# Late experts ordered by size, and VectorE's and ScalarE's weight pieces moved within each block

## The diff under test

- The place of an expert in the blocks is no longer its number: experts 0 to 2 keep theirs, the others stand in order of their number of blocks, the largest first. VectorE computes the order in `starts`, SyncE reads it and loads the weights of that expert. Block starts are spread so that place p begins at block 3 * (p - 2) or later.
- In the blocks VectorE makes the low halves behind the product (`mult`) and `y_factor`, not ahead of them. The scale is computed in two parts, one ahead of `a_low`, and one a block later behind it.
- In the blocks ScalarE makes its pieces (sums of squares and high halves) directly behind the Silu, two in each block, ahead of `y_high`.
- TensorE's small product for the scale stands between the two halves of the gate product.

```diff
+    FIXED = 3
+    PACE = 3
+    LARGE = 2 ** 12
...
-            def raw1(e):
+            def raw1(e, expert):
                 if e >= 2:
                     sp.wait_ge(low1_ready, KC * (e - 1))
-                sp.dma_start(stage[:, e % 2, 0:N1], w1[e]).then_inc(raw1_in[e % 2], 16)
-
-            def raw2(e):
-                sp.dma_start(stage[:, e % 2, N1:], w2[e]).then_inc(raw2_in[e % 2], 16)
+                sp.dma_start(stage[:, e % 2, 0:N1], w1[bass.ds(expert, 1)].rearrange("a p n -> (a p) n")).then_inc(raw1_in[e % 2], 16)
+
+            def raw2(e, expert):
+                sp.dma_start(stage[:, e % 2, N1:], w2[bass.ds(expert, 1)].rearrange("a p n -> (a p) n")).then_inc(raw2_in[e % 2], 16)
...
             def raw(e):
-                raw1(e)
+
+                if e == FIXED:
+                    sp.wait_ge(order_ready, 1)
+                expert = e if e < FIXED else sp.value_load(orderi[0:1, e - FIXED:e - FIXED + 1], min_val=0, max_val=E - 1)
+                raw1(e, expert)
                 sp.wait_ge(low2_ready, e - 1)
-                raw2(e)
+                raw2(e, expert)
...
+            pool.iota(weight[:, 1, 0:FIXED], [[-1, FIXED]], base=LARGE, channel_multiplier=0, allow_small_or_imprecise_dtypes=True)
+            pool.iota(weight[:, 1, FIXED:], [[-1, E - FIXED]], base=-FIXED, channel_multiplier=0, allow_small_or_imprecise_dtypes=True)
+            pool.iota(order_of[:, :], [[1, E - FIXED]], base=FIXED, channel_multiplier=0, allow_small_or_imprecise_dtypes=True)
...
-            def scale_of(e):
+            def scale_first(e):
 
                 dve.wait_ge(norm_done, e + 1)
                 b = norm_bank(e)
                 link(dve.tensor_scalar(nexp_i[:, e, :], wsum[:, e, :].bitcast(i32), 24, None, ALU.logical_shift_right))
                 dve.tensor_scalar(wscale[:, e, :].bitcast(i32), nexp_i[:, e, :], -EXP, 204.0 * EXP,
                                   ALU.mult, ALU.add).then_inc(scale_ready, 1)
-                link(dve.tensor_copy(nexp[:, e, :], nexp_i[:, e, :]))
+                mark(dve.tensor_copy(nexp[:, e, :], nexp_i[:, e, :]))
+
+            def scale_rest(e):
+
+                settle()
                 mark(dve.tensor_scalar(silu_e[:, e:e + 1].bitcast(i32), nexp[:, e, 0:1], 39.0, EXP, ALU.add, ALU.mult))
                 mark(dve.tensor_scalar(act_e[:, e:e + 1].bitcast(i32), nexp[:, e, 0:1], -EXP, 181.0 * EXP, ALU.mult, ALU.add))
                 link(dve.scalar_tensor_tensor(y_x[:, :], nexp[:, e, 0:1], 2.0, nexp[:, e, 1:2], ALU.mult, ALU.add))
                 link(dve.tensor_scalar(y_x[:, :], y_x[:, :], -81.0, 0.0, ALU.add, ALU.max))
                 link(dve.tensor_scalar(y_e[:, e, 0:1].bitcast(i32), y_x[:, :], 254.0, EXP, ALU.min, ALU.mult))
                 mark(dve.tensor_scalar(y_e[:, e, 1:2], y_e[:, e, 0:1], 1.0 / LOW, None, ALU.mult))
+
+            def scale_of(e):
+                scale_first(e)
+                scale_rest(e)
...
-                link(dve.tensor_tensor(cum[:, :, :], upto[:, :, :], nblk[:, :].unsqueeze(1).to_broadcast([P, E, E]), ALU.mult))
-                link(dve.tensor_reduce(bend[:, :], cum[:, :, :], AX.X, ALU.add))
-                link(dve.tensor_tensor(sstart[:, :], bend[:, :], nblk[:, :], ALU.subtract))
-                link(dve.tensor_scalar(sstart[:, :], sstart[:, :], float(P), None, ALU.mult))
+                link(dve.tensor_tensor(key[:, :], nblk[:, :], weight[:, 0, :], ALU.mult))
+                link(dve.tensor_tensor(key[:, :], key[:, :], weight[:, 1, :], ALU.add))
+                link(dve.tensor_tensor(ahead[:, :, :], key[:, :].unsqueeze(1).to_broadcast([P, E, E]),
+                                       key[:, :].unsqueeze(2).to_broadcast([P, E, E]), ALU.is_gt))
+                mark(dve.tensor_reduce(place[:, :], ahead[:, :, :], AX.X, ALU.add))
+                link(dve.tensor_tensor(ahead_n[:, :, :], ahead[:, :, :], nblk[:, :].unsqueeze(1).to_broadcast([P, E, E]), ALU.mult))
+                mark(dve.tensor_reduce(first[:, :], ahead_n[:, :, :], AX.X, ALU.add))
+                link(dve.tensor_tensor(at_place[:, :, :], place[:, :].unsqueeze(1).to_broadcast([P, E - FIXED, E]),
+                                       order_of[:, :].unsqueeze(2).to_broadcast([P, E - FIXED, E]), ALU.is_equal))
+                mark(dve.scalar_tensor_tensor(slack[:, :], place[:, :], float(PACE), first[:, :], ALU.mult, ALU.subtract))
+                link(dve.tensor_tensor(at_place[:, :, :], at_place[:, :, :], iota_e[:, :].unsqueeze(1).to_broadcast([P, E - FIXED, E]), ALU.mult))
+                mark(dve.tensor_tensor(ahead_n[:, :, :], ahead[:, :, :], slack[:, :].unsqueeze(1).to_broadcast([P, E, E]), ALU.mult))
+                link(dve.tensor_reduce(order[:, :], at_place[:, :, :], AX.X, ALU.add))
+                dve.tensor_copy(orderi[:, :], order[:, :]).then_inc(order_ready, 1)
+                link(dve.tensor_reduce(most[:, :], ahead_n[:, :, :], AX.X, ALU.max))
+                link(dve.scalar_tensor_tensor(most[:, :], most[:, :], float(PACE * (FIXED - 1)), slack[:, :], ALU.max, ALU.max))
+                link(dve.scalar_tensor_tensor(bstart[:, :], most[:, :], -float(PACE * (FIXED - 1)), first[:, :], ALU.add, ALU.add))
+                link(dve.tensor_scalar(sstart[:, :], bstart[:, :], float(P), None, ALU.mult))
...
             def block_experts():
-                                       bend[:, :].unsqueeze(1).to_broadcast([P, NB, E]), ALU.is_ge))
+                                       bstart[:, :].unsqueeze(1).to_broadcast([P, NB, E]), ALU.is_ge))
...
-                link(dve.tensor_scalar(bexp[:, :], bexp[:, :], float(E - 1), None, ALU.min))
+                link(dve.tensor_scalar(bexp[:, :], bexp[:, :], -1.0, None, ALU.add))
...
             low1_of(EARLY - 1, 0)
             for i in range(1, NB):
                 e = expert_of(i)
+                if late(i, 2) is not None:
+                    scale_first(late(i, 2))
                 a_low(i - 1)
+                if late(i, 3) is not None:
+                    scale_rest(late(i, 3))
+                mult(i, e)
+                y_factor(i, e)
                 if i == 1:
                     low1_of(EARLY - 1, 1)
+                if i == 2:
                     low2_of(EARLY - 1)
-                if late(i, 2) is not None:
-                    scale_of(late(i, 2))
                 for k in range(KC):
                     if late(i, 3 + k) is not None:
                         low1_of(late(i, 3 + k), k)
                 if late(i, 5) is not None:
                     low2_of(late(i, 5))
-                mult(i, e)
-                y_factor(i, e)
                 y_sum(i - 1)
...
                 silu(i, e)
                 if late(i, 1) is not None:
                     square1(late(i, 1), 1)
+                    square2(late(i, 1))
                 if late(i, 2) is not None:
                     high1_of(late(i, 2), 0)
+                    high1_of(late(i, 2), 1)
                 if late(i, 3) is not None:
                     high2_of(late(i, 3))
-                y_high(i - 1)
                 if late(i, 0) is not None:
                     square1(late(i, 0), 0)
-                if late(i, 1) is not None:
-                    square2(late(i, 1))
-                if late(i, 2) is not None:
-                    high1_of(late(i, 2), 1)
+                y_high(i - 1)
...
-            def up_side(i, s, e, side):
+            def up_side(i, s, e, side, between=None):
                 if side == 0:
                     pe.wait_ge(xt_in[i % 3], 16 * (i // 3 + 1))
                     pe.wait_ge(low2_ready, e + 1)
                 for k in range(KC):
+                    if k and between is not None:
+                        norm(between)
                     for x_, w_ in ((xTh, w1h), (xTh, w1l), (xTl, w1h)):
...
-                up_side(i, i % 3, e_up, 0)
-                if late(i, 2) is not None:
-                    norm(late(i, 2))
+                up_side(i, i % 3, e_up, 0, between=late(i, 2))
                 up_side(i, i % 3, e_up, 1)
```

More of the change, by code:

```diff
@@ L99, in gated_attention_moe @@
         steps = sb("steps", [P, E, NT])
-        upto = sb("upto", [P, E, E])
+        weight = sb("weight", [P, 2, E])
         cmean = sb("cmean", [C + 1, NBATCH])
@@ L153, in gated_attention_moe @@
         nblk = sb("nblk", [P, E])
-        cum = sb("cum", [P, E, E])
-        bend = sb("bend", [P, E])
+        key = sb("key", [P, E])
+        ahead, ahead_n = over, steps
+        place = sb("place", [P, E])
+        first = sb("first", [P, E])
+        slack = sb("slack", [P, E])
+        most = sb("most", [P, E])
+        bstart = sb("bstart", [P, E])
         sstart = sb("sstart", [P, E])
+        order_of = sb("order_of", [P, E - FIXED])
+        at_place = stats[:, :, :].rearrange("p t s -> p (t s)")[:, 0:(E - FIXED) * E].rearrange("p (a e) -> p a e", e=E)
+        order = sb("order", [P, E - FIXED])
+        orderi = sb("orderi", [P, E - FIXED], i32)
```

(12 more changed lines are left out.)

## The program it belongs to

```python
x = x + tanh(g_xattn) * xattn(layernorm(x), ctx_512, ...)     # attention of 4 x 256 x 256
x = x + tanh(g_ffn) * moe(layernorm(x))                      # T = 1024 tokens of 256

# moe: 8 experts, 2 per token, INTER = 512
logits = h @ router_w
top_logits, top_indices = top_k(logits, 2)
scores = softmax(top_logits)
# for every expert e, on the tokens that chose it
g, u = split(h @ w1[e])
y = (silu(g) * u) @ w2[e]
out = sum over both experts of scores * y + silu(h @ w_gate) * (h @ w_up) @ w_down
```

## Baseline

| | |
|---|---|
| median of 3 runs | 230.52 us (230.16 to 231.22) |
| the profiled execution's own time | 231.13 us |
| its span | 229.4 us |
| mean granted clock of TensorE, share of full speed | 0.983 |
| PE (TensorE matmul) busy | 205.3 us, 90% |
| DVE (VectorE) busy | 158.1 us, 69% |
| ACT (ScalarE) busy | 130.0 us, 57% |
| POOL (GpSimd) busy | 65.9 us, 29% |
| the 16 DMA engines | 132 GB/s on the mean, 30.32 MB |

### Its profile

One profiled execution on the slowest core, in us unless ns is written; L12 is line 12 of the kernel. 1 busy time (PEld: TensorE's weight loads), 2 busy tenths in 40 slices (PEclk: granted clock), 3 DMA queues, 4 the chain that ended last, 5 costly groups with the idle time before them and its releaser, 6 DMA issues.

```text
span 229.4 us, 4090 instructions
## 1 busy us (share of the span) xinstructions
PE 205.3 (90%) x1155; PEld 127.2 (55%) x1156; DVE 158.1 (69%) x458; ACT 130.0 (57%) x215; POOL 65.9 (29%) x66
## 2 busy tenths in 40 slices
PE   7987579999999999999979996979979999999930
PEld 2653244545888445577746563546546665665620
DVE  1779899986689896994386768676587744544430
ACT  2338849456891555382967866786866344345320
POOL 6000000000000000462023655364455676523422
PEclk9999979999999999999999999999999999999995
DMA  6999500002026300497559479699535465462232
GB/s 170 409 425 425 226 0 0 0 1 94 1 91 240 129 0 11 194 213 175 189 151 326 74 184 233 90 246 188 98 69 71 71 106 97 74 93 25 28 44 24
DMA packets 21896, 30.32 MB, mean 132 GB/s; under 512 B 13778, under 2 KB 17234, under 8 KB 20466
## 3 DMA queue, kind: packets, MB, share of 16 engines
q1 hardware_dynamic: 17312, 23.75, 33.2%
q0 software_dynamic: 4416, 6.03, 17.4%
q10 hardware_dynamic: 146, 0.27, 0.4%
HBM read 21.39 MB, written 5.64 MB: 118 GB/s over the span
## 4 chain that ended last, share of the span: by engine, by line
PE 68%; DVE 16%; issue 5%; ACT 4%; DMA 3%; POOLq 1%; DVEq 1%; ACTq 0%
PE bank L1121 19%; PE bank L1192 11%; PE bank L1139 7%; PE bank L1176 5%; PE bank L1178 5%; PE bank L1177 5%; PE bank L1129 4%; PE bank L1012 4%; PE bank L1142 3%; DMA out_rows<-early,rows 3%; DVE early L802 1%; DVE xT_sb L772 1%; PE bank L1081 1%; DVE early L622 1%; PE bank L1092 1%
## 5 line engine op out<-in xcount | busy, mean ns | idle before, releaser
L1121 PE MATMUL bank<-w1h,mid 128*128 x184 | 59.0, 379 | 0.0
L380 POOL DMA_INDIRECT mid<-h_rows,rows x23 | 24.5, 1065 | 109.9 <-DVE rows L723 90.0
L405 POOL DMA_INDIRECT out_rows<-early,rows x23 | 37.7, 1639 | 48.4 <-DMA out_rows<-early,rows 37.0
L1121 PE MATMUL bank<-w1l,mid 128*128 x92 | 34.9, 379 | 0.0
L1192 PE MATMUL bank<-wd_sb,early 128*128 128x256 f32 x128 | 29.0, 382 | 0.5 <-DVE early L622 0.5
L1121 PEld LDWEIGHTS bank<-w1h,mid 128*128 128x128 f16 x184 | 18.4, 100 | 18.5
L984 ACT ACTIVATE early<-bank,y_f 128x256 f32<-128x256 f32 x23 | 10.9, 473 | 28.3 <-PE bank L1142 26.4
L1192 PEld LDWEIGHTS bank<-wd_sb,early 128*128 128x128 f32 x128 | 24.0, 190 | 4.6 <-DVE early L622 1.3
L802 DVE SCALAR_TENSOR_TENSOR early<-early,bank 128x512 f16<-128x512 f16 x23 | 15.8, 687 | 15.2 <-ACT early L979 15.2
L1176 PE MATMUL bank<-hTh,wsh 128*128 128x512 f16 x64 | 24.2, 379 | 0.4 <-DVE wsl L562 0.4
L772 DVE SCALAR_TENSOR_TENSOR xT_sb<-bank,act_e,sg 128x512 f32<-128x512 f32 x23 | 17.2, 748 | 10.7 <-PE bank L1121 10.5
(11 more groups left out here) (187 smaller groups left out, 317.1 us busy)
## 6 DMA issues: line engine op xcount, KB each, us to landing
stage<-in_w SPq DMA_DIRECT2D x8, 1024.0 KB, 5.8
stage<-in_w SPq DMA_DIRECT2D x8, 512.0 KB, 5.5
xT_sb<-in_xT SPq DMA_DIRECT2D x2, 512.0 KB, 6.1
x_sb<-in_x SPq DMA_DIRECT2D x2, 512.0 KB, 6.7
w1l<-in_wg SPq DMA_DIRECT2D x1, 1024.0 KB, 9.1
w1l<-in_wu SPq DMA_DIRECT2D x1, 1024.0 KB, 11.1
wd_sb<-in_wd SPq DMA_DIRECT2D x1, 1024.0 KB, 18.9
h_rows<-w2l SPq DMA_DIRECT2D x2, 512.0 KB, 2.6
```

What stands on the lines that cost most here:

```text
L380: pool.indirect_dma_start(out=xg[b % NX], out_offset=None, in_=h_dram, in_offset=bass.IndirectOffsetOnAxis(ap=rows[:, b:b + 1], axis=0)).t ...
L405: pool.indirect_dma_start(out=out, out_offset=bass.IndirectOffsetOnAxis(ap=rows[:, b:b + 1], axis=0), in_=ysb[b % 3], in_offset=None, comp ...
L1121: last = pe.matmul(bank[(0, 2)[side]][:, :], x_[s][:, k * P:(k + 1) * P], w_[:, bass.ds(e, 1), k, side * F:(side + 1) * F].rearrange("p a ...
```

## On the chip

Faster: a run takes 2.9% less time than it did.

The changed kernel takes 224.69 us (median; 224.03 to 225.15), the kernel before in the same series 230.87 us. The ratio is 0.9714, with a 95% interval of 0.9687 to 0.9742: faster by 2.9%, some 6.2 us. The profiled execution after took 225.15 us, with a span of 223.4 us and a mean granted clock of 0.982 (0.983 before).

The account below looks back on a forecast made before the run. TensorE was taken to bound the blocks. 230.5 - 6.3 (waits for the product) + 0.8 (late pieces) + 0.9 (ordering) = 225.9 us, said as 226.0, with 224.0 to 229.0 holding it 8 times in 10.

Parts of the forecast that it names:

- Up to 6.3 us come off, 0.8 given back: Blocks from 100 us on: TensorE's six waits for VectorE's product ahead of the activation transposes go, 6.3 us, less 0.8 us.
- the 0.8 us given back for late pieces: Blocks where two pieces ahead of ScalarE's output copy, or a scale ahead of the split, are late: 0.8 us lost.
- ScalarE falls behind and TensorE loses 0.7 us a block: Eleven blocks with pieces: ScalarE late, TensorE loses 7.7 us, 232.8 us with the ordering; slower by over 0.5% given 0.07.
- The ordering adds 2.1 us on VectorE, of which 0.9 reach TensorE: In `starts`, ahead of the shared expert's sum: four small operations become sixteen, 2.1 us more, about half of it slack.
- The 1.5 us wait stays: TensorE's single wait ahead of a down product, 1.5 us, is not removed by the change.

## Looking back

### Why the prediction was right, and which of its sizes were off

The prediction was 226.0 us, between 224.0 and 229.0, faster with a chance of 0.84. Measured were 224.69 us against 230.87 before. "The stretch" below is the time from TensorE's first transposes of the activations in block 1 to its last down product: 107.53 us before, 99.78 after.

**The main cause.** TensorE bounds the blocks, and it stood idle ahead of transposing the activations because VectorE did up to 3 us of weight preparation (1.7 us of scale, 1.3 us of low half) between splitting the last block's activations and multiplying this block's. The change puts the low halves behind the product and half of the scale ahead of the split. With VectorE's old order put back alone the kernel took 229.67 us: that is 5.0 of the 6.2 us gained, and 5.7 of the 7.75 us that the stretch had lost. Within it the low halves are the larger part: with them alone moved behind the product, the kernel before fell from 231.10 to 227.03 us; with the scale alone put back whole, the changed kernel rose only to 225.77 us. VectorE has one queue and works through it in order (in block 5 the product began at 138.78 us, just when the low half ahead of it let it), so a piece that nobody wants yet costs as much as one that is due. The Trainium skill says so too ("PSUM — Partial Sum Buffer", section "Engine vs sequencer instructions": the queues of ScalarE, VectorE and GpSimd are strictly first in, first out), and the trace agrees.

**"Up to 6.3 us come off, 0.8 given back": the mechanism held, the size was too small.** The prediction took the waits ahead of the transposes, 6.3 us, for the gain in the blocks, less 0.8 for late pieces. The stretch shrank by 7.75 us, where that makes 5.5. Two things were wrong in it.

First, 6.3 us was the idle time of TensorE's matmul row (PE in the profile). The weight-load row (PEld) of the same transposes showed more. In the kernel before, from 100 us on:

```profile
PEld bank L1129 <- DVE xT_sb L772: 8.8, 9, 2.1
```

After, this line is absent. The weight-load row counts nine waits where the matmul row has six: in the others the modelled tail of an earlier matmul covers the gap. The wait of block 5 in both rows:

```profile
139.58 0.42 PEld L1129 LDWEIGHTS bank<-ident,xT_sb 128*128 128x128 f32 x4 [2.08 <-DVE xT_sb L772]
139.59 0.65 PE L1129 MATMUL bank<-ident,xT_sb 128*128 128x128 f32 x4 [1.80 <-DVE xT_sb L772]
```

In each of these comparisons the loss lay between the two rows, or at the lower one. Before against after it was 7.75 us, between 6.3 and 8.8. With the low halves put back ahead of the product alone the matmul row showed 0.8 us and the weight-load row 3.6 us; the stretch grew by 2.9 us. With VectorE's old order put back alone they showed 5.1 and 6.6 us; it grew by 5.7. With the scale alone put back whole they showed 1.3 and 2.4 us; it grew by 1.3. The Trainium skill ("Perfetto Trace Analysis", section "Tensor Engine Instruction (MATMUL, LD_WEIGHTS)") states that the profiler estimates the end of a matmul and doesn't observe it; the rows fit that, as the same wait in block 5 reads 1.80 us in one and 2.08 in the other.

Second, the 0.8 us given back for late pieces did not come. VectorE's wait in the blocks for ScalarE's half of the split, before and then after:

```profile
DVE early L802 <- ACT early L979: 15.2, 21, 1.0
```

```profile
DVE early L845 <- ACT early L1025: 4.7, 10, 0.9
```

Both engines' new orders have a share in this: with ScalarE's old order put back alone the wait was 8.6 us, with VectorE's old order 11.2. ScalarE's new order, with its pieces directly behind the Silu, made the split come earlier, though ScalarE is busy for 41.6 of the 50 us from 115 to 165: on the mean of blocks 2 to 14 its half began 0.91 us behind the start of the transposes, and 1.51 us with its old order put back alone.

**"ScalarE falls behind and TensorE loses 0.7 us a block": did not happen.** In the trace after, ScalarE never waits for a weight load in the blocks. The opposite holds: with ScalarE's old order put back alone the kernel took 228.39 us, 3.7 us more, as TensorE's small product for the scale, now in the middle of the gate product, waited in four blocks for the sum of squares of w2 (2.1 us in the matmul row, 4.0 in the weight-load row). This part of the change is needed by the other part; it is not by itself 3.7 us of the gain. The stretch stays 2.1 us shorter than before with VectorE's old order; the rest of the change has that. The order of the experts has no part in it, as without it, and with all else as changed, the stretch is 99.40 us, no longer than the 99.78 with it. No run divides the 2.1 us between ScalarE's order and the place of the small product.

**"The ordering adds 2.1 us on VectorE, of which 0.9 reach TensorE": right.** It added 2.10 us. TensorE lost 0.94 us once: the shared expert's up tiles follow each other by 2.59 us, and the one behind that sum began 3.53 us after its forerunner (75.38 and 78.91 us; the matmul row calls it 0.8). The other runs bear it out: from VectorE's first reduction to block 1's transposes it took 108.20 to 108.58 us in the three profiles without the ordering, and 109.15 to 109.57 in the five with it. VectorE had caught up before the row table was wanted: the table's last operation came 1.83 us later than before (93.45 and 95.28 us), which is this loss and the 0.86 us by which the first input load landed later, and next to nothing more. But the prediction left out that ordering by size brings nothing here: without it, with all else as changed, the kernel took 222.79 us (ratio 0.9664, against 0.9714 with it). By the traces 0.95 us of that is this wait and 0.4 us lies in the blocks; the rest of the 1.9 us between the medians is within the spread of the runs (222.60 to 224.20, and 224.03 to 225.15).

**"The 1.5 us wait stays": right.** It is the last down product, behind the last split, 1.5 us in both traces.

Both misses of size lie in the blocks, where the gain was put 2.25 us too low. The forecast gain was 4.6 us and the measured one 6.2 by the medians, 6.0 by the two profiled executions, in which a later first input load took 0.86 us back. The range held the outcome.

### What to carry to other kernels

On an engine that feeds the bottleneck, put background work behind the operation that the bottleneck waits for, and check the deadline that this moves: here each piece could come one product later, as long as the expert's first block came behind it. Cost a late operand by start-to-start times of the bottleneck's groups. Here the idle time of the matmul row was a lower bound of the loss, and that of the weight-load row an upper one. And when two engines' pieces form a chain (sum of squares, small product, scale), their places move together: with the small product in its early place and ScalarE's piece in its late one, the kernel took 3.7 us more.

### What the runs showed of the hardware

- TensorE's matmul row can understate waits for an operand: it showed 0.8 us in four waits (the weight-load row 3.6 us in nine) where the stretch grew by 2.9 us, and 5.1 us in four (6.6 us in six) where it grew by 5.7 us. Where it showed 1.3 us in four, the stretch grew by just that.
- The landing of the very first input load differs from run to run: VectorE's first reduction, which waits for it, started between 4.97 and 5.83 us in eight profiles. That is 0.4% of this kernel's time, and all that comes behind shifts with it.
